# Row bias tables of an attention kernel: built in pieces during the projections and kept in DRAM

### Which function is being tuned?

```python
qkv = _gn(x).reshape(b, s, d) @ w_qkv                  # b 2, s 3072, d 512
attn = jnp.einsum('bhqd,bhkd->bhqk', q, k) * scale
attn = attn + (rel_row_tab[rel_row] + rel_col_tab[rel_col])   # by head
attn = jax.nn.softmax(attn, axis=-1)
out = jnp.einsum('bhqk,bhkd->bhqd', attn, v)
x = x + out.reshape(b, s, d) @ w_out
```

### Which lines change?

The sums, roundings and low parts of all 40 tables (8 heads x 5) are made during projection tiles 1 to 10, two tables to a set of 128 partitions, in four pieces of 128 x 448. GpSimd makes the sum, ScalarE rounds it, VectorE takes the low part, and SyncE's queue stores each piece in DRAM. In the attention SyncE loads each table of 64 x 1792 by one DMA, and the building steps in the loops of VectorE, ScalarE and GpSimd are gone. The projection loops of all engines are written out instead of looped.

```diff
+ROW_TILES = range(1, 11)
...
+def row_piece(n, m):
+    if n in ROW_TILES and m < 8:
+        yield (n - ROW_TILES[0]) * 8 + m
...
-        def over_tiles(eng, tile, between=None):
...
-                with eng.Fori(1 if b == 0 else 0, NTT // 2 - 1) as i:
-                    pair(i, False)
+        def over_tiles(tile, between=None):
+            for n in range(B * NTT):
+                b, t = divmod(n, NTT)
+                tile(n, b, t, n % 2, divmod(n + 1, NTT) if n + 1 < B * NTT else None)
...
@@ SyncE, projections
+            def store_piece(q):
+                p, part = divmod(q, ROW_PARTS)
+                sp.wait_ge(rows_ready, q + 1)
+                sp.dma_start(
+                    rows_dram[2 * p:2 * p + 2].rearrange("t r n -> (t r) n")[
+                        :, part * UP * CB:(part + 1) * UP * CB],
+                    pieces[:, q % 2].bitcast(F32)).then_inc(rows_stored[q % 2], 16)
+                if part == ROW_PARTS - 1 and p + 2 < ROW_PAIRS:
+                    load_pair(p + 2)
...
@@ SyncE, start of the attention
             for c in BLOCKS[0]:
                 load_k(0, 0, c)
+                load_rows(0, ROW_ORDER.index(c + NCB - 1))
             for c in BLOCKS[0]:
                 load_v(0, 0, c)
+            for n in range(NCB, ND):
+                load_rows(0, n)
...
@@ SyncE, head
-                    if gg == 5 and not last:
-                        sp.wait_ge(rows_summed, LOW_PARTS * ND * (h + 1))
-                        load_row_tables(h + 1)
+                    if gg == 8 and not last:
+                        load_rows(h + 1, 0)
+                    if gg == 10 and not last:
+                        load_rows(h + 1, 1)
+                    if gg == 0 and not first:
+                        load_rows(h, 3)
+                        load_rows(h, 4)
...
+                        if b == 1:
+                            load_rows(nh, 2)
...
@@ TensorE, scores
-                        pe.wait_ge(rows_ready, LOW_PARTS * (ND * h + table + 1))
+                        pe.wait_ge(rows_in[table], 16 * (h + 1))
...
@@ ScalarE, projections
+            def round_piece(q):
+                act.wait_ge(rows_summed, q + 1)
+                wait(act, rows_stored[q % 2], 16 * (q // 2))
+                nc.scalar.activation(pieces[:, q % 2], piece_sum[:], ACT.Copy).then_inc(rows_rounded, 1)
...
@@ GpSimd, projections
+            for q in range(ROW_PAIRS * ROW_PARTS):
...
+                wait(pool, rows_ready, q)
+                nc.gpsimd.tensor_tensor(
+                    piece_sum.rearrange("p (u j) -> p u j", j=CB),
+                    row[:, part * UP:(part + 1) * UP].unsqueeze(2).to_broadcast([128, UP, CB]),
+                    col.unsqueeze(1).to_broadcast([128, UP, CB]), ALU.add).then_inc(rows_summed, 1)
...
@@ VectorE, projections
+            def low_piece(q):
+                dve.wait_ge(rows_rounded, q + 1)
+                r = pieces[:, q % 2]
+                V.scalar_tensor_tensor(out=r, in0=r.bitcast(F32), scalar=neg_lo_t[:], in1=piece_sum[:],
+                                       op0=ALU.mult, op1=ALU.add).then_inc(rows_ready, 1)
...
@@ ScalarE, VectorE and GpSimd, attention: all of round_rows, sum_rows, low_rows and their calls
-                            for at, (n, ahead) in ROW_BUILDS.items():
-                                for late in range(2):
...
-                                    low_rows(ND * (h + ahead - over) + n, ROW_ORDER[n], 2 * late + i)
...
-                                    sum_rows(ND * (h + ahead) + n, ROW_ORDER[n], 2 * late + i)
```

More of the change, by code:

```diff
@@ L68 @@
 ROW_ORDER = (4, 3, 2, 1, 0)
-ROW_BUILDS = {(8, 3): (0, 1), (10, 3): (1, 1), (11, 2): (2, 1), (0, 3): (3, 0), (2, 3): (4, 0)}
-LOW_PARTS = 4
-FIRST_ROWS = 3
+ROW_TABLES = HEADS * len(ROW_ORDER)
+ROW_PAIRS = ROW_TABLES // 2
+ROW_PARTS = 4
+UP = WR // ROW_PARTS
+ROW_TILES = range(1, 11)
 BIAS_ORDER = (2, 1, 0, 3, 4)
 BIAS_AT, BIAS_PER = (1, 0), 2
-ROWS_USED = {0: (8, 0), 1: (10, 0), 2: (11, 4), 3: (0, 0), 4: (0, 0)}
 SUM_BATCH = 3
@@ L80 @@
 ADDS = NP - 1
-def batch_after(gg, k, n):
-    return divmod(gg * NK + k + n, NK)
+def row_piece(n, m):
+    if n in ROW_TILES and m < 8:
+        yield (n - ROW_TILES[0]) * 8 + m
 def bias_columns(gg, k):
@@ L101, in adds_through, with attention_kernel @@
     return max(s, 1)
-def attention_kernel(nc, xT, w_qkv, w_out, row_win, col_win, row_rows, col_rows, col_less, neg_lo,
+def attention_kernel(nc, xT, w_qkv, w_out, row_win, col_win, row_pairs, col_pairs, less_pairs, neg_lo,
                      onehots, avg_in, outT):
@@ L119, in attention_kernel @@
         inv_dram = nc.dram_tensor("inv_scratch", [B, HEADS, S], F32).ap()
+        rows_dram = nc.dram_tensor("rows_scratch", [ROW_TABLES, D, WR * CB], F32).ap()
         with ExitStack() as one:
@@ L129, in attention_kernel @@
             small = sb("small", [128, 336], F32, one)
+            pair_t = sb("pair_t", [128, 2, WR + 2 * CB], F32, one)
+            piece_sum = sb("piece_sum", [128, UP * CB], F32, one)
+            pieces = sb("pieces", [128, 2, UP * CB], F32R, one)
+            neg_lo_t = sb("neg_lo_t", [128, 1], F32, one)
             avg = small[:, 0:128]
@@ L137, in attention_kernel @@
             rows = sb("rows", [128, ND, WR * CB], F32R, two)
-            rows_sum = sb("rows_sum", [128, WR * CB], F32, two)
             k_max = sb("k_max", [128, B, NCB, KU // 2], F32R, two)
@@ L153, in attention_kernel @@
             col_t = sb("col_t", [128, ND, CB], F32, two)
[L154 to L157, removed]
             maxes = sb("maxes", [128, 2, GT, NCB], F32, two)
@@ L161, in attention_kernel @@
             inv_t = sb("inv_t", [128, B, IW], F32, two)
-        n_rows = WR * CB
-        p_flat = pT.rearrange("p a h n -> p (a h n)")
-        sums_of = [rows_sum[:], p_flat[:, 0:n_rows], p_flat[:, 2 * 2 * GQ:2 * 2 * GQ + n_rows]]
         with ExitStack() as three:
@@ L207, in attention_kernel @@
         bias_in = sem("bias_in")
-        rows_in = sem("rows_in")
+        pair_in = [sem(f"pair_in{k}") for k in range(2)]
+        neg_lo_in = sem("neg_lo_in")
+        rows_stored = [sem(f"rows_stored{k}") for k in range(2)]
+        rows_in = [sem(f"rows_in{n}") for n in range(ND)]
         bias_ready = sem("bias_ready")
@@ L256, in wait @@
                 eng.wait_ge(s, value)
-        def over_tiles(eng, tile, between=None):
[L260 to L271, removed]
-                with eng.Fori(1 if b == 0 else 0, NTT // 2 - 1) as i:
-                    pair(i, False)
-                pair(NTT // 2 - 1, True)
+        def over_tiles(tile, between=None):
+            for n in range(B * NTT):
+                b, t = divmod(n, NTT)
+                tile(n, b, t, n % 2, divmod(n + 1, NTT) if n + 1 < B * NTT else None)
+                if n == 0 and between:
+                    between()
         def over_heads(eng, head):
@@ L294, in projection_over @@
                 eng.wait_ge(v_stored[s], VST0 + 16 * B * NTT)
+            for par in range(2):
+                eng.wait_ge(rows_stored[par], 16 * ROW_PAIRS * ROW_PARTS // 2)
         block = ctx.enter_context(nc.Block())
@@ L309, in _, with load_pair @@
                         sp.dma_start(w_raw, w_qkv[c * 128:(c + 1) * 128, :]).then_inc(w_loaded, 16)
+            def load_pair(p):
+                sp.dma_start(pair_t[:, p % 2, 0:WR], row_pairs[p]).then_inc(pair_in[p % 2], 16)
+                sp.dma_start(pair_t[:, p % 2, WR:WR + CB], col_pairs[p]).then_inc(pair_in[p % 2], 16)
+                sp.dma_start(pair_t[:, p % 2, WR + CB:], less_pairs[p]).then_inc(pair_in[p % 2], 16)
+            def store_piece(q):
[7 more added lines that the diff above has]
+                    load_pair(p + 2)
+            sp.dma_start(neg_lo_t[:], neg_lo).then_inc(neg_lo_in, 16)
+            for p in range(2):
+                load_pair(p)
             def store(n, b, t, par, following):
@@ L320, in store @@
                         ).then_inc(qk_stored[m % 4], 16)
+                    for q in row_piece(n, m):
+                        store_piece(q)
                 for s in range(4):
@@ L326, in store @@
                     ).then_inc(v_stored[s], 16)
-            over_tiles(sp, store)
+            over_tiles(store)
             projection_over(sp)
@@ L364, in load_bias_tables, with load_rows @@
                 sp.dma_start(col_t[:], col_win[h]).then_inc(bias_in, 16)
[L366 to L369, removed]
+            def load_rows(h, n):
+                sp.dma_start(rows[D:128, ROW_ORDER[n], :].bitcast(F32), rows_dram[h * ND + n]).then_inc(rows_in[n], 16)
             def set_max_row(h, gg, t):
@@ L402, in _ @@
                 sp.dma_start(hots_in[D:128, par, :], onehots).then_inc(onehots_loaded, 16)
-            sp.dma_start(neg_lo_t[D:128], neg_lo).then_inc(onehots_loaded, 16)
             load_bias_tables(0)
@@ L406, in _ @@
             load_k_max(0, 0)
-            load_row_tables(0)
             load_q_lo(0, 0)
@@ L578, in project @@
```

(60 more changed lines are left out.)

### What does the profiler show before the change?

How to read it: one execution, slowest core, us unless ns; L and a number is a source line. 1 busy time by engine, 2 the same in 40 slices (tenths; PEclk the granted TensorE clock), 3 DMA queues, 4 the chain that set the end, 5 groups by cost and what they waited for, 6 DMA issues and landing times. The chain is left out here.

```text
span 3535.2 us, 64306 instructions
## 1 busy us (share of the span) xinstructions
PE 3219.5 (91%) x22280; PEld 2003.1 (57%) x22280; DVE 2198.2 (62%) x3316; ACT 1756.1 (50%) x2123; POOL 2654.6 (75%) x1082
## 2 busy tenths in 40 slices
PE   4999949999999999989999999899999999999567
PEld 3888825555555555555555555555555555555455
DVE  6332267568656865786578657865786578654233
ACT  2222226754774477447744774477457744444110
POOL 0000058999998899989988998899989988999422
PEclk9999969999999999999999999999999999999788
DMA  6655621211121112011202120212020202021898
GB/s 226 176 155 158 172 62 32 57 35 49 33 61 27 51 33 61 24 53 33 61 24 56 28 61 24 57 28 61 24 61 24 62 23 59 24 56 33 197 285 236
DMA packets 276319, 263.27 MB, mean 74 GB/s; under 512 B 174480, under 2 KB 175504, under 8 KB 274960
## 3 DMA queue, kind: packets, MB, share of 16 engines
q1 hardware_dynamic: 275984, 258.99, 26.8%
HBM read 157.65 MB, written 101.06 MB: 73 GB/s over the span
## 5 line engine op out<-in xcount | busy, mean ns | idle before, releaser
L886 POOL TENSOR_TENSOR acc_p<-acc_p,pT 128x1024 f32<-128x1024 f32 x864 | 2104.3, 2436 | 182.5 <-ACT pT L780 107.8
L1048 DVE CUSTOM_DVE_ANT_0 junk<-ps,bias 128x1024 bf16<-128x1024 f32 x1152 | 1410.6, 1225 | 835.1 <-PE ps L595 823.9
L780 ACT ACTIVATE pT<-ps 128x1024 f32<-128x1024 f32 x1152 | 1117.4, 1022 | 1024.7 <-PE ps L640 1014.9
L659 PE MATMUL ps<-pT,v_sb 128*64 128x512 f32 x4608 | 1116.6, 605 | 0.0
L640 PE MATMUL ps<-q_rows,rows 63*128 63x256 f32 x4608 | 920.4, 280 | 0.0
L631 PE MATMUL ps<-q_hi,k_st 64*128 64x512 f32 x2304 | 914.4, 397 | 0.0
L629 PE MATMUL ps<-q_hi,k_st 64*128 64x512 f32 x2304 | 911.5, 396 | 0.1
L633 PE MATMUL ps<-q_rows,k_st 64*128 64x512 f32 x2304 | 901.3, 391 | 0.0
L640 PEld LDWEIGHTS ps<-q_rows,rows 63*128 63x128 f32 x4608 | 868.0, 188 | 23.0
L595 PE MATMUL ps<-k_max,q_hi 64*128 64x512 f32 x2304 | 549.9, 462 | 175.7 <-DVE maxes L1048 155.0
L595 PEld LDWEIGHTS ps<-k_max,q_hi 64*128 64x128 f32 x2304 | 280.1, 185 | 626.3 <-DVE maxes L1048 559.2
(11 more groups left out here) (71 smaller groups left out, 2231.3 us busy)
## 6 DMA issues: line engine op xcount, KB each, us to landing
q_scratch<-qk_stage SPq DMA_DIRECT2D x96, 256.0 KB, 3.8
k_scratch<-qk_stage SPq DMA_DIRECT2D x96, 256.0 KB, 3.2
q_hi<-q_scratch SPq DMA_DIRECT2D x192, 128.0 KB, 2.8
k_st<-k_scratch SPq DMA_DIRECT2D x48, 512.0 KB, 3.9
o_scratch<-o_stage SPq DMA_DIRECT2D x96, 256.0 KB, 2.1
o_in<-o_scratch SPq DMA_DIRECT2D x96, 256.0 KB, 12.6
x_sb<-in_xT SPq DMA_DIRECT2D x8, 1536.0 KB, 10.4
v_scratch<-v_stage SPq DMA_DIRECT2D x48, 256.0 KB, 2.6
```

Of the source, the lines that this page charges most:

```text
L659: mm = nc.tensor.matmul(ps_o[half * D:(half + 1) * D, :], v_sb[:, j, :], pT[:, pair_buffer(at, s), half, :], start=(s == 0), stop=(s == NP ...
L780: nc.scalar.activation(pT[:, pair_buffer(gg, s)], ps[:, bank:bank + 2, :], ACT.Exp).then_inc(exp_done, 1)
L886: nc.gpsimd.tensor_tensor(dst[:], src, pT[:, pair_buffer(gg, s)], ALU.add).then_inc(pool_added, 1)
L1048: nc.vector.tensor_tensor_reduce(out=junk[:, c, :], in0=banks.rearrange("p a n -> p (a n)"), in1=bias[:, (odd + gl // HG) % 2, cb - c + NC ...
```

### What were the times without the change?

| | |
|---|---|
| time, median of 3 | 3543.27 us |
| the profiled execution's own time / its span | 3536.98 us / 3535.2 us |
| busy share: PE, DVE, ACT, POOL | 91%, 62%, 50%, 75% |
| mean granted TensorE clock | 0.975 |
| stretch 300 to 400 us (projections): PE, DVE, ACT, POOL busy, DMA share | 100.00, 29.34, 27.55, 0.00 us, 0.60 |
| stretch 1200 to 1564 us (attention): PE, DVE, ACT, POOL busy | 344.21, 255.04, 214.12, 331.79 us of 364 |
| table sums on VectorE (L1019, 64 x 448), whole span | 148 parts, 216.8 us |
| low parts of the tables (L1031, from `rows_sum`), whole span | 152 parts, 237.8 us |
| GpSimd's additions (L886, 128 x 1024), 1298 to 1424 us | 44 of the main form, mean 2386 ns |

### What did the forecast say?

The prediction took TensorE's pace to bound the attention once VectorE has only the maxima. It summed 3543 - 165 (tables) - 17 (start) + 5 (stores) = 3366 us and took 3360 us, range 3310 to 3410 us.

### Faster or slower?

New time over old: 0.9476, so faster.

The changed kernel takes 3354.64 us (median of 4 runs, 3350.6 to 3365.86) against 3543.69 us before (median of 4). The ratio is 0.9476, with a 95% interval of 0.9447 to 0.9504. The profiled execution took 3357.95 us, with a span of 3356.2 us.

A forecast was written before the change was run, and what follows sets the result against it.

The forecast's parts named there:

- The free rate: Attention without table builds: 56 exponentials pass in 126 us, 2.25 us each, at TensorE's pace, with TensorE waiting for nothing.
- The cost of a table: Attention: each table build on VectorE delays TensorE by 3.5 to 5.5 us; 37 builds removed save 130 to 203, taken 165.
- eight parts that take 12.3 us: Attention, one table build: VectorE's parts make the maxima late, and TensorE stands 5.6 us before its next maximum product.
- The start: Start of attention: VectorE spends 23.4 us on three tables between first maxima; loads replace them, so 17 us gain counted.
- The projections: Projection tiles: 80 pieces meet a saturated TensorE; 18 MB of added stores raise DMA share to near 0.8, costing 5 us.
- The slower kernel that was feared: Projections: piece stores delay q, k, v stores in one queue, TensorE waits some 20 us a tile; 3560 us, slower 0.04.
- The sum: Whole kernel: 3543 - 165 - 17 + 5 = 3366 us, taken as 3360 us because the free rate suggested somewhat more.
- The limit: Attention: GpSimd's additions, eleven a group at 2.39 us, need 26.2 of 27.0 us, leaving the gain but little beyond.

### Why was the prediction right?

The forecast was 3360 us in a range of 3310 to 3410 us, the measured time is 3354.64 us.

**Main cause.** The row tables' steps on VectorE sat in its queue between the row maxima that TensorE waits for. A part of 64 x 448 takes 0.62 us (a sum) or 0.68 us (a low part) by itself, but with two SBUF inputs it meets GpSimd's additions and lasted about 1.5 us on average, more than the 0.95 us that VectorE has free between two maxima. So it made the next maximum late, and with it TensorE, the exponentials and the additions; and it held up GpSimd's additions themselves. This was shown from both ends: with VectorE's parts alone put back into the changed kernel it took 3501.98 us, 147 of the 189 us gained; with parts of the same 448 columns and one input, 0.62 us each, 3349.87 us; with one-input parts of 1.42 us, 3491.59 us, all against 3354.64 us. In the traces of before and after the attention fell from 2785.6 to 2607.5 us, of which GpSimd shows 121.1 us as idle time and 55.6 us as shorter additions.

**The free rate.** The prediction took 2.25 us for an exponential, from a stretch without builds, as the pace of the whole attention once the builds are gone. Measured over all 1152: 2.26 us. This carried the forecast.

**The cost of a table.** It was put between 3.5 us (from TensorE's idle time over a head) and 5.5 us (from the rate of exponentials in one build), 130 to 203 us for 37 tables, and 165 us was taken. Measured 178.1 us, or 4.8 us each. The idle time was the worse reading: in the attention TensorE's idle time fell from 132.5 to 5.9 us, only 3.4 us a table, and the rest of the loss stood in its busy time, 2653.1 us before and 2601.6 us after for the same matmuls. The rate of finished work does not have this fault, though one build alone read too high.

**What was not seen.** The prediction spoke of eight parts that take 12.3 us and took their length for the cost of the work. More than half of it was waiting for GpSimd: eight such parts take 5.2 us undisturbed. The forecast did not need this, since it was taken from the disturbed rows, but a forecast of a smaller change from the same rows would have failed: with the parts put back at half or double width the changed kernel took 3502.84 and 3471.35 us where the part lengths seemed to promise 3355 to 3415 and 3680.

**ScalarE.** Its roundings between the exponentials were rightly left out of the sum: 40 of them put back alone gave 3351.82 us. They were not tried together with VectorE's parts.

**The start.** 17 us were counted for the three tables at the start of the attention, out of 23.4 us of VectorE work between the first maxima. That reading was wrong: four of its 16 low parts, 6.4 us from 528 to 539 us, belong to a fourth table, which is already one of the 37, and the three tables had 17.0 us. That the number taken was the same is luck. 14.9 us came, and the last wait there is now 5.1 us for the DMA of the maxima; no run put back the work of the start.

**The projections.** 5 us were counted for the pieces and their stores; this step failed in the harmless direction. The DMA share rose to 0.82 as forecast (near 0.8) and ScalarE stood 126.5 us for stores, but TensorE stayed busy for 100 of 100 us and the stage ended 1.3 us sooner. The slower kernel that was feared, with the stores of q, k and v falling behind those of the pieces in the one queue until TensorE waits, did not come.

**The sum.** The forecast is nearer to the measured time than its terms are, and that is luck in part. The 165 us was the middle of two readings; the lower one alone gives 3401 us by the same sum, the higher 3328 us. In the two traces the attention gained 13 us more than the 165 and the projections 6 us more than counted, while the last part of the kernel, in which nothing was counted, took 15 us longer.

**The limit.** GpSimd's additions were to leave the gain standing and little beyond. After the change GpSimd is busy for 2500.4 us of the 2607.5 us of the attention, with about 0.1 us between additions, and TensorE shows hardly any idle time either (4.3 us ahead of its maximum products from 540 to 3080 us); which of the two would give way first was not tried.

**Open.** VectorE's parts put back alone do not bring everything back. From the first exponential to the first of the eighth head, with 35 tables on the way, it was 2450.0 us before, 2282.2 us after and 2420.6 us with the parts put back, so 29.5 of 167.9 us stayed away. Of these, 21.9 us are missing in the ninth and tenth group of the heads (48.9 us before, 27.0 us with the parts put back), where the kernel before has a step that neither the prediction nor the run counted: ahead of the next head's first sum VectorE also subtracted the columns, again with two SBUF inputs. Instruction groups of the kernel before, 540 to 3080 us:

```profile
L1031 DVE SCALAR_TENSOR_TENSOR rows<-rows,neg_lo_t,rows_sum 64x448 fp32r<-64x448 f32 x144 | 219.4, 1524 | 5.3 <-ACT rows L766 0.2
...
L766 ACT ACTIVATE rows<-rows_sum 64x1792 fp32r<-64x1792 f32 x36 | 61.1, 1697 | 0.9
...
L1011 DVE TENSOR_TENSOR rcol_t<-rcol_t,rless_t 128x80 f32<-128x80 f32 x7 | 13.7, 1952 | 0.0
```

The seven subtractions took 13.7 us, nearly all of it in gaps that a sum overran as well. They are the likeliest cause of the larger part of the 29.5 us, but no run put them back, so this is not shown, and the rest stays open. Waits between the steps of a table are not it: VectorE waited 0.2 us for roundings, and ScalarE was idle 0.9 us ahead of them. Adding up what each part took over the 0.95 us gap does not settle it either: this gives 161 us for the parts of before, but 170 us for the 40 tables put back, which cost 153.3 us.

### What carries over to other kernels?

Ask of work in an engine's queue not how busy the engine is, but how long one piece is against the gap between the operations that others wait for: with one input, pieces of 0.62 us in a gap of 0.95 us were free, and pieces of 1.42 us cost the excess each time. Read the length of a piece where it will run, since a VectorE operation with two SBUF inputs beside a GpSimd that is always adding waits for the addition under way, and cutting it finer only makes it wait more often (16 parts a table cost as much as eight here). To price the removal of such work, take the rate of finished work in a stretch that is free of it, not the idle time of a pipelined engine.

### What was not expected of the hardware?

- A VectorE operation with two SBUF inputs took 0.39 to 2.58 us for 224 columns and 1.09 to 3.28 us for 896 beside GpSimd's additions of 2.4 us; four times the columns took 1.5 times as long on average. A reduction with one input took 609 to 621 ns in the same place.
- GpSimd's additions were held up too: 2382 ns without such parts, 2458 ns with parts of 448 columns, 2502 ns with 896. Few wide parts cost the attention less in all (117.5 us) than many narrow ones (158.2 us) with the same columns.
